# Four graph layers on eight cores: mask words, the end of layer 0 and the last sums of layer 3 rearranged

**Profile.** One profiled execution on the slowest core, in us unless ns is written; L12 is line 12 of the kernel. 1 busy time (PEld: TensorE's weight loads), 2 busy tenths in 40 slices (PEclk: granted clock), 3 DMA queues, 4 the chain that ended last, 5 costly groups with the idle time before them and its releaser, 6 DMA issues.

```text
span 134.7 us, 2933 instructions; the slowest of 8 cores (133.4 to 134.7 us)
## 1 busy us (share of the span) xinstructions
PE 119.3 (89%) x1052; PEld 95.2 (71%) x1053; DVE 103.7 (77%) x326; ACT 79.0 (59%) x155; POOL 56.8 (42%) x72
## 2 busy tenths in 40 slices
PE   5988989989799959989991799999999999799980
PEld 5965546427266749869990789999996345699980
DVE  0667888796988994873649945999998968979981
ACT  3057485975755664899513427980084868979520
POOL 2579539599999911418978400000250000000040
PEclk9999999999999999999999599999999999999999
DMA  3997999956896999890000000000000000000014
GB/s 92 170 218 82 110 154 145 176 49 124 167 142 128 197 185 163 95 215 7 0 5 0 0 0 5 0 0 0 5 0 2 0 0 0 5 0 0 7 50 115
DMA packets 24866, 9.48 MB, mean 70 GB/s; under 512 B 21392, under 2 KB 23568, under 8 KB 24848
## 3 DMA queue, kind: packets, MB, share of 16 engines
q1 hardware_dynamic: 23696, 7.15, 31.1%
q0 software_dynamic: 1152, 2.10, 11.6%
HBM read 5.57 MB, written 0.52 MB: 45 GB/s over the span
## 4 chain that ended last, share of the span: by engine, by line
PE 47%; SPq 11%; DVE 10%; POOL 10%; ACT 7%; issue 6%; DMA 6%; POOLq 0%; DVEq 0%; ACTq 0%
SPq L697 8%; PE scores L1046 5%; DMA xs<-in_x 4%; PE spare L833 4%; PE turned L1120 3%; PE scores L1120 3%; POOL minus L806 3%; SPq L694 3%; PE turned L1046 3%; PE spare L1046 3%; DMA codeT<-code 2%; PE out_ps L1120 2%; PE out_ps L833 2%; POOL val_lo L825 2%; DVE z L1480 2%
## 5 line engine op out<-in xcount | busy, mean ns | idle before, releaser
L728 POOL TENSOR_TENSOR rstd<-var_eps,minus_half 128x4 f32<-128x4 f32 (+2 forms) x12 | 9.9, 827 | 31.4 <-DVE minus_mean L1538 31.3
L1273 ACT ACTIVATE hn<-xs,norm_bias,rstd 128x128 f32<-128x128 f32 x20 | 8.3, 486 | 16.3 <-POOL norm_bias L735 16.3
L833 PE MATMUL out_ps<-ident 128*128 128x128 f32 x76 | 12.6, 338 | 1.6 <-POOL ident L718 1.6
L833 PEld LDWEIGHTS out_ps<-ident 128*128 128x128 f32 x76 | 12.2, 253 | 1.6 <-POOL ident L718 1.6
L760 POOL TENSOR_TENSOR src_lo<-probs,src_hi 128x1024 f16<-128x1024 f32 x6 | 12.8, 2133 | 0.5
L812 POOL TENSOR_TENSOR xs<-xs,upd 128x256 f32<-128x256 f32 x2 | 1.5, 753 | 27.1 <-ACT upd L1396 27.1
L1424 ACT ACTIVATE probs<-z,exp_bias 128x1024 f32<-128x1024 f32 x8 | 9.2, 1152 | 5.7 <-DVE exp_bias L1470 4.0
L660 PE MATMUL out_ps<-val_hi,pT 128*128 128x128 f16 x56 | 9.7, 219 | 2.1 <-DVE xs L1828 2.1
L1336 ACT ACTIVATE src_lo<-scores 128x512 f32<-128x512 f32 x12 | 7.0, 596 | 4.8 <-DVE scores L1650 4.7
L662 PE MATMUL out_ps<-val_hi,pT 128*128 128x128 f16 x56 | 9.7, 219 | 0.0
L661 PE MATMUL out_ps<-val_lo,pT 128*128 128x128 f16 x56 | 9.7, 219 | 0.0
(11 more groups left out here) (321 smaller groups left out, 368.9 us busy)
## 6 DMA issues: line engine op xcount, KB each, us to landing
code<-in_adj POOLq DMA_DIRECT2D x8, 256.0 KB, 8.7
xs<-in_x SPq DMA_DIRECT2D x2, 256.0 KB, 4.2
w_later<-in_later SPq DMA_DIRECT2D x1, 384.0 KB, 7.0
w_early<-in_early SPq DMA_DIRECT2D x1, 256.0 KB, 5.3
out_x<-xs SPq DMA_DIRECT2D x1, 256.0 KB, 2.6
w_early<-in_early SPq DMA_DIRECT2D x1, 195.5 KB, 5.8
codeT<-code SPq DMA_TRANSPOSE x8, 3.3
out_x<-xs SPq DMA_DIRECT2D x1, 128.0 KB, 2.4
```

The costliest lines, as they stand in the source:

```text
L728: ins = nc.gpsimd.tensor_tensor(rstd[:, b:e], var_eps[:, b:e], minus_half[:, b:e], ALU.pow)
L833: nc.tensor.matmul(bank[:, 0:P], ident[:, :], ident[:, :], start=True, stop=True)
```

**Timings so far.**

| | before |
|---|---|
| time, median of 3 runs | 137.52 us |
| profiled execution's own time | 136.54 us |
| its span, slowest core (all cores 133.4 to 134.7) | 134.7 us |
| granted TensorE clock, median of die 0 / die 1 | 0.993 / 0.987 |
| busy: PE / DVE / ACT / POOL | 119.3 / 103.7 / 79.0 / 56.8 us |
| chain that ended last: PE / SPq / DVE / POOL / ACT | 47 / 11 / 10 / 10 / 7% of the span |

**Reference program.**

```python
h = relu(layernorm(x)); x = x + _L0_gnn_ref(h, adj, ...)  # typed attention: scores by edge type, softmax, att @ val
h = relu(layernorm(x)); x = x + _L1_gnn_ref(h, adj, W, B) # leaky(nodes @ B + mean over neighbours of nodes @ W)
h = relu(layernorm(x)); x = x + _L2_gnn_ref(h, adj, W, a) # additive attention, softmax over neighbours, att @ Wh
h = relu(layernorm(x)); x = x + _L3_gnn_ref(h, adj, A)
# x: (8, 1024, 128) f32; adj: (8, 1024, 1024) int32, values 0 and 1
def _L3_gnn_ref(hidden, adj, A):
    e = leaky_relu(einsum('bid,kd,bjd->kbij', h, A, h), 0.2)
    alpha = where(adj == t + 1, e[t], -9e15) for t in 0..3       # here only t = 0 ever holds
    return einsum('bij,bjd->bid', softmax(alpha, axis=-1), h)
```

**Patch.** The mask words come after the layer norm statistics of layer 2, and are made by a product and a sum in place of a comparison and a product. At the end of layer 0, `turn` of tile 7 comes ahead of `out` of tile 5, which goes to another bank (`SPARE`); `add` of tile 7 and its statistics come ahead of layer 1's evacuations. In layer 3 the second block is summed key tile by key tile over all eight row tiles; `settle`, `share` and `share_add` take six tiles, VectorE's own divisions two; three stores in place of four.

```diff
-SHARED_ADDS = 4
+SHARED_ADDS = 6
-STORES = ((0, 4), (4, 6), (6, 7), (7, 8))
+STORES = ((0, 4), (4, 6), (6, 8))
...
-    beside[(10, "D")] = [("fill",) + t0, ("fill",) + t1, ("warm", 3, (1,) + g0, TURNED + 1), ("empty",) + t0,
-                         ("empty",) + t1, ("fill",) + p0] + norm(1, *g1) + [("fill",) + t2, ("fill",) + p1]
+    last = [("stats", 1, 7, 8), ("rstd", 1, 7, 8)]
+    beside[(10, "D")] = [("fill",) + t0, ("fill",) + t1, ("warm", 3, (1,) + g0, TURNED + 1)]
+    beside[(10, "D")] += [("add", 0, 7, 7)] + last if not all_types else []
+    beside[(10, "D")] += [("empty",) + t0, ("empty",) + t1, ("fill",) + p0] + norm(1, *g1)
+    beside[(10, "D")] += [("fill",) + t2, ("fill",) + p1]
...
-    order += [("stats", 1, 7, 8), ("rstd", 1, 7, 8), ("empty",) + t2, ("empty",) + p0, ("fill",) + p2, ("empty",) + p1]
-    order += [("words", j) for j in MASKED_ON_PE] if not all_types else []
+    order += last if all_types else []
+    order += [("empty",) + t2, ("empty",) + p0, ("fill",) + p2, ("empty",) + p1]
...
-    order += [("warm", 6, (2,) + g0, OUT)] + [("stats", 2) + g2, ("rstd", 2) + g2] + norm(2, *g1) + [on_dve, ("empty",) + t0, on_act]
+    order += [("warm", 6, (2,) + g0, OUT)] + [("stats", 2) + g2, ("rstd", 2) + g2]
+    order += [("words", j) for j in MASKED_ON_PE] if not all_types else []
+    order += norm(2, *g1) + [on_dve, ("empty",) + t0, on_act]
...
     for b in range(0, SHARED_ADDS, 2):
         order += [("settle", b, b + 2), ("share", b, b + 2), ("share_add", b, b + 2)]
-    for t in range(SHARED_ADDS, R):
-        order += [("mix_tile", t), ("settle", t, t + 1)]
-    return order
+    return order + [("settle", SHARED_ADDS, R)]
...
-    events += at("add", 4) + at("out", 5) + at("add", 5) + at("turn", 7) + at("out", 6) + beside.get((R + 1, "D"), [])
-    events += at("add", 6) + at("out", 7) + beside.get((R + 2, "D"), [])
-    return events + at("add", 7)
+    events += at("add", 4) + at("turn", 7) + at("out", 5) + at("add", 5) + at("out", 6) + beside.get((R + 1, "D"), [])
+    return events + at("add", 6) + at("out", 7) + beside.get((R + 2, "D"), [])
...
-        def out_bank(t):
+        def out_bank(t, early=False):
-            return banks[SPARE if t == R - 1 else OUT][:, 0:D]
+            return banks[SPARE if t == R - 1 or early and t == R - 3 else OUT][:, 0:D]
...
-            o = (b % 2) * (D + 1) if b < 4 else 0
-            bank = banks[(SCORES, SCORES, SCORES + 1, SCORES + 1, SCORES + 2, SCORES + 3, SPARE, OUT)[b]]
-            return bank[:, o:o + (e - b) * (D + 1)]
+            o = (b % 2) * (D + 1)
+            return banks[SCORES + b // 2][:, o:o + (e - b) * (D + 1)]
...
-                            nc.gpsimd.tensor_scalar(minus[:, j, :], codeT[:, j, :], 0.0, MASKED, ALU.is_equal, ALU.mult
+                            nc.gpsimd.tensor_scalar(minus[:, j, :], codeT[:, j, :], -MASKED, MASKED, ALU.mult, ALU.add
...
-                            for t in range(4 if block else R):
+                            for t in range(R):
...
-                        elif ev[0] == "mix_tile":
-                            ... (a row tile's four matmuls of the second block)
...
-                            if g >= 1:
-                                pe.wait_ge(x_added, added(layer, t) - (t == R - 1))
-                            to = out_bank(t)
+                            if not all_types and t == R - 3:
+                                wait_emptied(pe, [s for s in before(ev) if bank_of(s) == SPARE])
+                            elif g >= 1:
+                                pe.wait_ge(x_added, added(layer, t) - (t == R - 1 or not all_types and t == R - 2))
+                            to = out_bank(t, not all_types)
```

More of the change, by code:

```diff
@@ L1111, in _ @@
                                 pe.wait_ge(bent, bent_upto(6))
-                            for t in range(4 if block else R):
+                            for t in range(R):
+                                if (block, k, t) == (1, 0, 4):
+                                    pe.wait_ge(bent, bent_upto(7))
                                 if j in MASKED_ON_PE and t == 0:
@@ L1773, in _ @@
                             _, b, e = ev
-                            dve.wait_ge(second_mixed, e // 2 if e <= 4 else e - 2)
+                            dve.wait_ge(second_mixed, e // 2)
                             dve.wait_ge(faded, (e - 1) // 3 + 1)
@@ L1827, in _ @@
                             dve.wait_ge(inv_ready, g + 1)
-                            nc.vector.scalar_tensor_tensor(xs[:, t, :], out_bank(t),
+                            nc.vector.scalar_tensor_tensor(xs[:, t, :], out_bank(t, not all_types),
                                                            row_inv[:, g % 4:g % 4 + 1], xs[:, t, :],
```

**Forecast.** The prediction took a chain of waits as the bound, with GpSimd the limit in layer 1. Its terms, -2.95 - 1.2 + 1.8 = -2.35 us, led from 137.52 to 135.2 us, range 133.2 to 136.8.

**After the run.** The edit saved 1.2% of the run time.

| | before | after |
|---|---|---|
| time, median | 137.62 us (4 runs, 136.91 to 138.6) | 135.87 us (4 runs, 135.4 to 136.13) |
| ratio | | 0.9879, 95% interval 0.9837 to 0.9921 |
| profiled execution's span, slowest core | 134.7 us | 133.9 us |
| median span of the eight cores | 134.15 us | 133.05 us |
| start of layer 3's mix, median core (range) | 114.5 us (113.6 to 115.8) | 112.1 us (111.5 to 112.4) |

The kernel became 1.2% faster. The mix begins 2.4 us earlier on the median core, and 1.3 us of that is given back behind it. Medians and ratios in this document leave out four slow runs, in which one die's cores ran longer at a lower clock or the time was over 1.5% above the fastest: one of the kernel with the old end (148.07 us) and three of the kernel before (138.67, 138.83 and 139.21 us).

A forecast was written before the change was run, and what follows sets the result against it.

The forecast's parts named there:

- The wait in layer 1: Layer 1: with the words moved, GpSimd adds VectorE's first update at about 65; everything behind moves forward by 2.95 us.
- The words' new place is off the chain: Behind layer 2's statistics, in GpSimd's idle stretch: the words cost nothing there, since layer 3 reads them 25 us later.
- is then of no weight: Mask words at their new place: whether product and sum are quicker than the comparison does not matter; no size given.
- The end of layer 0: Out of tile 5 stops waiting for add of tile 4 (0.89 us), add of tile 7 comes earlier: 1.2 us saved.
- The longer end: End of layer 3: sums complete together within 1.8 us, then three GpSimd additions and three queued stores: 1.8 us more.
- the last addition of GpSimd: End of layer 3: GpSimd adds three pairs at 0.73 us each, from about 131.0 to 133.2 us.
- the third issue: End of layer 3: three stores queue at up to 0.65 us each, the last issued at about 133.7, not 131.9.
- The sum: Whole kernel: -2.95 - 1.2 + 1.8 = -2.35 us, from 137.52 to 135.2 us.

**Why the prediction's time came out and some of its steps did not.**

The prediction was 135.2 us, the time 135.87, inside its range of 133.2 to 136.8. The main cause of the gain is the mask words: with the words alone put back as they were, the changed kernel takes 138.95 us, 3.1 us more, and is slower than the kernel before (137.7). The comparison and product held GpSimd for 7.4 us in layer 1, while VectorE's finished update lay waiting to be added.

- **The wait in layer 1, forecast 2.95 us.** Right in place and mechanism: VectorE's statistics start 3.4 us earlier on the slowest cores of the two traces. The size was that of one core. VectorE waited 2.95 us on two cores of the kernel before and 1.5 to 1.8 us on the other six, as on core 0:

```profile
68.19 0.49 DVE L1512 BATCH_NORM_STATS2 stats<-xs 128x6 f32<-128x128 f32 x2 [1.78 <-POOL xs L769]
```

In the mean of the eight cores the stretch from the first pooling matmul to these statistics became 2.2 us shorter (8.6 to 6.4). The forecast also left out TensorE's clock. Ahead of layer 2 TensorE waited 2.3 to 3.7 us before and 0.7 us after; between 72 and 84 us the granted clock was 0.86 on five of the eight cores before and 1.00 on all eight after. Here are core 4 before and core 2 after (PE, PEld, DVE, ACT and POOL busy, granted clock, DMA share, GB/s):

```profile
72.00:84.00 12.00, 9.09 (x94) 8.61 (x95) 8.48 (x31) 5.60 (x17) 3.29 (x5) 0.86 0.01 1
```

```profile
72.00:84.00 12.00, 10.87 (x123) 9.97 (x122) 9.40 (x25) 7.33 (x20) 3.50 (x4) 1.00 0.00 1
```

The Trainium skill, TensorE: Matmul & The Clock Gate, Part 1, says that throttled is the default state and activity releases it. These rows agree in part: in these two traces the clock fell only where TensorE had waited long, but on one core it fell after 2.27 us and on another it stayed at 1.00 after 2.95.
- **"The words' new place is off the chain", and whether product and sum are quicker "is then of no weight".** This step failed, in both halves. The words' result is needed late, but while GpSimd makes them they hold up VectorE: `hn` beside them took 1.08 us in place of 0.28, until the first word was finished, and TensorE waited for it. From the start of layer 2's first rstd to layer 3's mix all eight cores therefore take 44.2 us; the three cores of the kernel before whose clock stayed at 1.00 took 43.4, the other five 44.0 to 44.3, so the longer `hn` used up what the steadier clock gave back. And the quicker operation is what matters: by product and sum the two words take 2.17 us, not 7.36, and end at 62.3, before the update they used to block, at 64.0. With product and sum at the old place the kernel took 134.69 us, 1.2 us less than the change as made. The Trainium skill, SBUF — State Buffer, section "Who interferes with whom", says that VectorE in a 2-port mode and GpSimd take turns: whoever issues first has the shared ports for the whole instruction, and the other waits. It adds that a VectorE instruction with two inputs in SBUF contends with a GpSimd instruction that reads SBUF. The trace agrees: the fp32 `hn` from SBUF to SBUF began just behind the first word and ended at 74.85, the word at 74.77, while `hT_lo`, one of whose inputs is in PSUM, kept its 0.68 us beside the second word.
- **The end of layer 0, forecast 1.2 us.** The term was mis-sized: with the old order back the kernel took 0.56 us more, and in the traces the first pooling matmul came 11.87 us behind the start of out of tile 4 in place of 11.3. TensorE's 0.89 us wait for add of tile 4 is gone, and add of tile 7 comes 6.6 us behind the start of out of tile 4 in place of 8.8, but ScalarE takes tile 7's norm in its place behind layer 1's evacuations, at 58.51 us though its rstd was there at 56.4.
- **The longer end, forecast 1.8 us.** Right in sign, and too large: with the old end back the kernel took 134.8 us, 1.1 us less. Of its steps the last addition of GpSimd was forecast 17.4 us behind the start of the mix and came at 17.1, and the third issue at 17.9 and came at 17.6 to 18.1. What the forecast lacked is the base: it took core 4 of the kernel before, whose four stores went out without delay. On six of its other seven cores the stores queued already (single issues of 1.1 to 2.0 us), so from the mix to the end its median core needed 19.6 us, not core 4's 18.9. It also missed that GpSimd's three additions would stretch VectorE's last two from 0.62 to 1.43 us; with the sums taken row tile by row tile they don't overlap, and the 0.81 us is gone from the trace.
- **The sum.** In the mean of the eight cores of the two traces, layer 1's first pooling matmul comes 0.7 us earlier, the stretch from there to layer 2's statistics is 2.2 us shorter, the one from there to the mix 0.3 us longer, and the one from the mix to the end 1.35 us longer: 1.25 us in all, where the median times show 1.75. The forecast for the same stretches was 1.2, 2.95, 0 and 1.8 us, or 2.35. Its two gains were 1.25 us too large, its loss 0.45 too large, and 0.3 us was missing; that they partly cancel is luck, and brought the time as near as it came. The 3.1 us for the words is a time of the slowest core, and more than these 2.2. With the words as before the mean granted clock of a core was below 0.98 on 55 of 80 cores in ten runs, in the changed kernel on 1 of 32 in four; in the traces of the two kernels the slowest cores' spans differ by 3.8 us (137.7 and 133.9) and the median cores' by 1.7 (134.8 and 133.05).

What stays open: why single store issues take 0.4 us on one core and 1 to 2 us on another; why the clock falls on one core and not on another with the same wait; and what the 1.2 us between the words' two places holds beyond the 0.8 us of the longer `hn`.

**What to carry to other kernels.**

Work moved into an engine's idle time is not free if that engine shares a path to memory with one on the chain: look at what runs beside the new place, instruction by instruction, and first ask whether the work can be made short where it stands. Here one changed pair of operations was worth more than the move.

When a stage is reordered so that all results come at the same moment, the followers (divisions, additions of two engines) run beside each other and stretch each other. Count them from the time the first result is there.

Read a term's size from all cores, not from the slowest one of one execution. Here the slowest core had the longest wait in layer 1 (2.95 us, 1.5 to 1.8 on six others) and stores that did not queue, and both terms came out too large.

**What the runs showed of the hardware that was not expected.**

- GpSimd made a 128x1024 word tile (f16 to bf16) in 1.05 us by multiply and add with two constants, and in 3.64 us by is_equal and multiply: 3.5 times as long for the same result.
- A VectorE `tensor_scalar` of 128x128 f32 in SBUF took 1.08 us in place of 0.28 beside such a GpSimd instruction; two `scalar_tensor_tensor` of 128x128 f32 on SBUF took 1.43 us in place of 0.62 beside GpSimd's 128x256 additions (0.72 to 0.77 us each).
- In the kernel before TensorE waited 2.3 to 3.7 us ahead of layer 2 on its eight cores, and the granted clock then fell on five of them (a mean of 0.86 over 12 us), not in the order of the waits: it fell with 2.27 us on one core and stayed at 1.00 with 2.95 on another. With a wait of 3.9 us one core had 0.52 over 4 us. With a wait of 0.7 us all eight cores of the changed kernel stayed at 1.00, but one core each of two of its variants fell to 0.60 from 76 to 80 us all the same.
- An issue of an output store on the SyncE queue took from 0.37 to 2.02 us, most often long for the second or third of a group that followed closely.
